# A prologue in another order: weight norms on TensorE, row scalings on GpSimd, row statistics by sums and squares

## The chip, the core and the metric

The kernel runs on one core of a Trainium2 chip. Its engines are TensorE (matrix products, with weight loads beside them), VectorE, ScalarE and GpSimd; SyncE only issues transfers. The metric is the device time of one execution in microseconds (us).

## The reference

Four blocks of 512 rows of 512 values (x) go through two gated steps.

```python
x = x + tanh(g_xattn[0]) * xattn(layernorm(x), ctx_2048)
x = x + tanh(g_ffn[0]) * moe(layernorm(x), Wg, w1, w2)
```

The first step quantises the normalised rows in blocks of 1x128 and the context in blocks of 128x128 to an 8-bit float and back (divide by the block's largest magnitude, round, multiply again), and multiplies the two, per block of rows. The second is a mixture of experts: logits of 8 experts for each of 2048 rows, the best two of each row, at most 640 rows for an expert; each expert computes relu(rows @ w1) @ w2 with w1 of 512x2048 and w2 of 2048x512, and the results are added to the rows with the softmax weights.

## The kernel before, in words

A long prologue computes the first step, the second norm, the choice of experts and the first expert's row list. A loop over eight experts follows, in which TensorE multiplies without a break; w1 and w2 are split into a high and a low half of 16 bits, and each product has three passes.

The prologue works on four blocks b of four tiles m of 128 rows. Each engine has its own list of steps, written out by hand in the order in which they are issued; engines run their lists in order and wait for one another through semaphores. VectorE takes the statistics of a block (`row_stats`), the reciprocal root (`row_root`, by `refine`), the scales of the row blocks (`row_scales`), the largest magnitudes of the context (`context_top`, `context_most`, `context_scales`), and rounds: `round_rows(b, h)` for half a block of rows and `round_context(b)` for a context, two steps each (`snap_to`, L1250, and `snap_back`, L1254). ScalarE centres (`centre`), scales (`up`, `down`, 128 columns at a time, L898) and takes magnitudes; GpSimd scales whole contexts (L414) and takes the low halves of normalised rows (`low_rows`, L438). TensorE turns the rows (`turn_x`), multiplies (`attend`, L553), and VectorE adds the product to the rows (`residual`, L1272) and takes their statistics (L1276). ScalarE normalises, TensorE turns again and computes logits (`router`, L581). `choose`, `place`, `first_places` and `first_onehots` find the first expert's rows, `first_rows` writes their list (row_next, L1391), and GpSimd gathers the rows (L466), which TensorE turns for the first expert.

Beside this the first expert's weights are scaled: ScalarE squares w1 and w2 with a running sum (`square`, L947), TensorE adds over partitions (`sums`), VectorE and ScalarE make a power of two (`first_norm`, `norm_root`, `first_scale`); ScalarE writes w1's high half (`split_w1`) and VectorE its low half (`low_w1`, L1350).

The lists are ahead of the loop in the text of each engine; the loop's code starts with `expert`.

## Time and profile before

| | us |
|---|---|
| median of 3 runs (879.48 to 882.71) | 882.15 |
| profiled execution | 880.33 |
| its span, first to last instruction | 878.6 |
| busy in the span: TensorE, VectorE, ScalarE, GpSimd | 809.0, 606.6, 365.2, 235.3 |
| first product of the first expert starts | 172.07 |

The span is cut into what lies ahead of the expert loop and the loop. A busy time says how long an engine had instructions under way; the idle time ahead of an instruction and what ended it say whom it waited for. Two engines that get into each other's way show as one instruction that is longer than others of its form.

### The profile page before, as it was taken

Reading aid. Unit: us, or ns where it says so; the run is one execution under the profiler, and the core shown is the slowest. Engines: PE = TensorE matmul, PEld = TensorE weight load, DVE = VectorE, ACT = ScalarE, POOL = GpSimd, SP = SyncE. Lnnn points to the kernel's source line nnn. Section 1 sums busy time; section 2 is a strip of 40 time slices with the busy share of each in tenths; the row PEclk is TensorE's granted clock in tenths of the full one; section 3 lists DMA queues with packets and bytes.
Section 4 is the critical chain, followed back from the end, with each engine's and each line's share of the span. In section 5 each row is a group of like instructions: output and inputs, shape, how many; then the busy total and the mean of one; then the engine's idle time right before and its main releaser. Section 6 shows DMA issues by size and latency. Waiting matters only on the chain.

```text
span 878.6 us, 12028 instructions
## 1 busy us (share of the span) xinstructions
PE 809.0 (92%) x4249; PEld 385.9 (44%) x4250; DVE 606.6 (69%) x988; ACT 365.2 (42%) x587; POOL 235.3 (27%) x208
## 2 busy tenths in 40 slices
PE   0287999599999999999999999999999999999996
PEld 0133558344444444444444444444444444444442
DVE  6999768877486786778677567856785678565430
ACT  4798996444223440434142414240434043414310
POOL 2232332676343033203310332033203320232010
PEclk9999987599999999999999999999999999999998
DMA  8600733585295259436742665266525743512000
GB/s 305 271 0 1 262 122 143 140 283 98 73 242 202 95 120 281 125 121 133 244 143 95 134 226 154 95 126 233 155 95 112 248 152 99 111 56 62 1 25 24
DMA packets 79305, 123.16 MB, mean 140 GB/s; under 512 B 43406, under 2 KB 43422, under 8 KB 75184
## 3 DMA queue, kind: packets, MB, share of 16 engines
q1 hardware_dynamic: 68080, 93.33, 34.2%
q0 software_dynamic: 10912, 29.50, 12.3%
q8 instruction: 15, 0.25, 0.1%
q14 instruction: 10, 0.08, 0.0%
q10 hardware_dynamic: 288, 0.00, 0.0%
HBM read 96.52 MB, written 18.95 MB: 131 GB/s over the span
## 4 chain that ended last, share of the span: by engine, by line
PE 79%; DVE 11%; ACT 3%; issue 2%; DMA 2%; POOL 1%; SPq 0%; POOLq 0%; DVEq 0%; ACTq 0%
PE mm L843 38%; PE mm L773 36%; PE mm L813 2%; ACT region L898 1%; PE mm L752 1%; PE mm L553 1%; DVE region L1212 1%; DVE region L1223 1%; DMA w_stage<-in_ctx 1%; DVE region L1254 1%; DVE region L1250 1%; PE mm L581 1%; DVE region L1272 1%; DVE bn L1276 1%; DMA region<-x_split,row_next 1%
## 5 line engine op out<-in xcount | busy, mean ns | idle before, releaser
L843 PE MATMUL mm<-region,w_split 128*128 128x512 f16 x1536 | 334.7, 381 | 1.8 <-ACT region L995 1.8
L773 PE MATMUL mm<-region 128*128 128x512 f16 x1536 | 335.8, 379 | 0.0
L843 PEld LDWEIGHTS mm<-region,w_split 128*128 128x128 f16 x1536 | 150.5, 98 | 184.7 <-issue 4.6
L773 PEld LDWEIGHTS mm<-region 128*128 128x128 f16 x1536 | 148.6, 98 | 181.5 <-issue 4.2
L1128 ACT ACTIVATE region<-mm 128x512 f16<-128x512 f32 x128 | 76.4, 597 | 309.5 <-PE mm L843 309.5
L1553 DVE SCALAR_TENSOR_TENSOR region<-mm,region 128x512 f16<-128x512 f32 x128 | 88.5, 691 | 104.8 <-ACT region L1128 104.8
L479 POOL DMA_INDIRECT out<-region,back_now x40 | 63.9, 1598 | 169.5 <-DVE region L1566 141.3
L1556 DVE SCALAR_TENSOR_TENSOR region<-w_stage,w_scale,region 128x512 f16<-128x512 f32 x128 | 96.1, 751 | 0.0
L1131 ACT ACTIVATE region<-w_stage,w_scale 128x512 f16<-128x512 f32 x128 | 91.1, 712 | 0.0
L1341 DVE TENSOR_REDUCE top<-w_stage 128x1 f32<-128x512 f32 x112 | 75.9, 678 | 1.3 <-DMA w_stage<-in_L_ffn_w 1.3
L1350 DVE SCALAR_TENSOR_TENSOR w_split<-w_stage,w_scale,w_split 128x2048 f16<-128x2048 f32 x32 | 73.7, 2348 | 1.7 <-DVE region L1582 1.7
L466 POOL DMA_INDIRECT region<-x_split,row_next x40 | 41.8, 1045 | 103.6 <-issue 89.9
L1566 DVE SCALAR_TENSOR_TENSOR region<-mm,gate_now,region 128x512 f32<-128x512 f32 x32 | 24.0, 749 | 64.9 <-PE mm L773 64.7
L1345 DVE TENSOR_REDUCE top<-w_stage 128x1 f32<-128x2048 f32 x28 | 62.6, 2276 | 0.0
L456 POOL PARTITION_ALL_REDUCE peak_all<-peak x14 | 5.1, 362 | 212.4 <-DVE peak L1321 212.3
L883 ACT ACTIVATE w_split<-w_stage,w_scale 128x2048 f16<-128x2048 f32 x32 | 61.6, 1991 | 0.0
L1139 ACT ACTIVATE region<-mm 128x512 f16<-128x512 f32 x32 | 19.2, 599 | 99.7 <-PE mm L752 59.8
L1571 DVE SCALAR_TENSOR_TENSOR region<-mm,region 128x512 f16<-128x512 f32 x32 | 22.1, 691 | 48.0 <-ACT region L1139 48.0
L472 POOL DMA_INDIRECT region<-out,row_next x40 | 42.9, 1072 | 30.9 <-DMA out<-region,back_now 19.8
L898 ACT ACTIVATE region<-region 128x128 f32<-128x128 f32 x128 | 38.8, 389 | 4.4 <-DVE region L1217 4.3
L497 POOL DMA_INDIRECT lists<-notes,goals x32 | 31.8, 994 | 13.4 <-issue 8.9
L529 PE MATMUL xT_ps<-region 128*16 128x128 f32 x4 | 1.4, 352 | 26.6 <-POOL marks L409 16.2
(195 smaller groups left out, 592.4 us busy)
## 6 DMA issues: line engine op xcount, KB each, us to landing
w_stage<-in_L_ffn_w SPq DMA_DIRECT2D x64, 1024.0 KB, 6.1
x_split<-region SPq DMA_DIRECT2D x8, 512.0 KB, 3.6
out<-region SPq DMA_DIRECT2D x4, 1024.0 KB, 7.4
region<-in_x SPq DMA_DIRECT2D x3, 1024.0 KB, 14.0
w_stage<-in_ctx SPq DMA_DIRECT2D x2, 1024.0 KB, 10.5
region<-in_ctx SPq DMA_DIRECT2D x2, 1024.0 KB, 14.4
region<-in_x SPq DMA_DIRECT2D x4, 256.0 KB, 5.7
region<-x_split,row_next POOLq DMA_INDIRECT x40, 4.8
```

Of the source, the lines that this page charges most:

```text
L479: pool.indirect_dma_start(out_rows, bass.IndirectOffsetOnAxis(ap=back_now[:, s:s + 1], axis=0), acc[:, s, :], None, bounds_check=S - 1, oo ...
L773: mm = pe.matmul(mm2[s % 2][:, :], hidden[:, hh, f, s * P:(s + 1) * P], w2_split[:, wh, f, :], start=(f == 0 and hh + wh == 0), stop=(f == ...
L843: mm = pe.matmul(products(f), w1_split[:, wh, k, f * P:(f + 1) * P], xT[:, xh * KD + k, 0:WIDE], start=(k == 0 and wh + xh == 0), stop=(k ...
L883: nc.scalar.activation(w1_split[:, 0, k, :], w1_stage[:, k, :], ACT.Copy, scale=w_scale[:, 0:1]).then_inc(q["w1_hi"], 1)
L898: last = nc.scalar.activation(xq[b % 2][:, j * P:(j + 1) * P], xq[b % 2][:, j * P:(j + 1) * P], ACT.Copy, scale=scales[:, b, j:j + 1])
L1128: nc.scalar.activation(hidden[:, 0, f, 0:WIDE], products(f), ACT.Relu).then_inc(q["hidden_hi"], 1)
L1131: nc.scalar.activation(w2_split[:, 0, f, :], w2_stage[:, f, :], ACT.Copy, scale=w_scale[:, 1:2]).then_inc(q["w2_hi"], 1)
L1341: return V.tensor_reduce(top1[:, i:i + 1], part, X, ALU.max, apply_absolute_value=True)
L1345: return V.tensor_reduce(top2[:, k:k + 1], w2_stage[:, WF * k:WF * (k + 1), :].rearrange("p f d -> p (f d)"), X, ALU.max, apply_absolute_v ...
L1350: V.scalar_tensor_tensor(w1_split[:, 1, k, :], w1_stage[:, k, :], w_scale[:, 0:1], w1_split[:, 0, k, :], ALU.mult, ALU.subtract).then_inc( ...
L1553: V.scalar_tensor_tensor(hidden[:, 1, f, 0:WIDE], products(f), 0.0, hidden[:, 0, f, 0:WIDE], ALU.max, ALU.subtract).then_inc(q["hidden_don ...
L1556: V.scalar_tensor_tensor(w2_split[:, 1, f, :], w2_stage[:, f, :], w_scale[:, 1:2], w2_split[:, 0, f, :], ALU.mult, ALU.subtract).then_inc( ...
```

## The change

Only the prologue changes. The squares of w1 and w2 go from ScalarE to TensorE: `gram` multiplies 128x128 pieces of a weight (its upper 16 bits) by themselves, and VectorE adds up the diagonal (`first_norm`); the root of the norm is taken by halving the exponent's bits. The second norm's statistics no longer come from `bn_stats`: the residual gives a row sum (`accum_out`), `norm_mean` makes the mean of it, and ScalarE squares the centred rows (`square_rows`). Most scalings of rows go from ScalarE to GpSimd, by halves up (`rows_up`) and by tiles down (`rows_down`); `low_rows` of blocks 0, 2 and 3 are there by halves, of block 1 on VectorE. The context's scaling up of block 0 goes from VectorE to GpSimd; up of block 2 and down of block 3 go from GpSimd to ScalarE. Small operations are merged (`inverse_root`, signs and constants folded in). x block 0 comes in one transfer. The order of all lists is new.

```diff
         @block.sync
         def _(sp):
             for b in range(B):
-                if b == 0:
-                    for m in range(MT):
-                        sp.dma_start(x_all[:, m, :], x_t[:, m, :]).then_inc(x0_in[m], 16)
-                else:
-                    sp.dma_start(x_all[:, b * MT:(b + 1) * MT, :], x_t[:, b * MT:(b + 1) * MT, :]).then_inc(x_in[b], 16)
+                sp.dma_start(x_all[:, b * MT:(b + 1) * MT, :], x_t[:, b * MT:(b + 1) * MT, :]).then_inc(x_in[b], 16)
                 sp.dma_start(ctx[b].rearrange("p (k n) -> p k n", k=KD), ctx_t[b]).then_inc(ctx_in_sem[b], 16)
...
         @block.gpsimd
         def _(pool):
-            pool.dma_start(wg_sb[:, :, :], wg_t).then_inc(q["consts_in"], 16)
-            for t, v in ((ident32, 0.0), (ident16, 0.0), (before, 0.0), (ones16, 1.0), (ones32, 1.0), (lower_e, 0.0),
-                         (warm, 1.0), (spare, 0.0), (zeros, 0.0)):
+            for t, v in ((eps4, 4.0 * EPS), (eps_row, 4.0 * D * D * EPS), (unit448, 1.0 / FP8_MAX), (ident32, 0.0), (ones32, 1.0), (ident16, 0.0),
+                         (before, 0.0), (ones16, 1.0), (lower_e, 0.0), (spare, 0.0), (zeros, 0.0)):
                 last = nc.gpsimd.memset(t[:], v)
             last.then_inc(q["const_base"], 1)
             pool.wait_ge(q["const_base"], 1)
-            pool.dma_start(lists_flat, zeros[:, :]).then_inc(q["zeros_in"], 16)
...
-            def rows_by_blocks(b, scales):
-                parts = xq[b % 2].rearrange("p (j n) -> p j n", n=P)
-                return nc.gpsimd.tensor_tensor(parts, parts, scales.unsqueeze(2).broadcast_to([P, MT * KD, P]), ALU.mult)
-
-            def rows_up(b):
+            def rows_up(b, h):
                 pool.wait_ge(q["x_up_ready"], b + 1)
-                rows_by_blocks(b, x_up[:, b, :]).then_inc(x_upped[b], 2)
-
-            def rows_down(b):
-                pool.wait_ge(q["x_rounded"], 2 * b + 2)
-                rows_by_blocks(b, x_deq[:, b, :]).then_inc(xq_ready[b], MT)
-
-            def low_rows(b):
-                pool.wait_ge(q["xn_hi"], 2 * b + 2)
-                nc.gpsimd.tensor_tensor(xn_split[:, :, 1, :], xn[:, :, :], xn_split[:, :, 0, :],
-                                        ALU.subtract).then_inc(split_ready[b], 2)
-
-            nc.gpsimd.tensor_tensor(warm[:, 0:1], warm[:, 1:2], warm[:, 1:2], ALU.mult)
+                half = xq[b % 2][:, 2 * h * D:(2 * h + 2) * D].rearrange("p (j n) -> p j n", n=P)
+                scales = x_up[:, b, 2 * h * KD:(2 * h + 2) * KD].unsqueeze(2).broadcast_to([P, 2 * KD, P])
+                nc.gpsimd.tensor_tensor(half, half, scales, ALU.mult).then_inc(x_upped[b], 1)
+
+            def rows_down(b, ms):
+                for m in ms:
+                    pool.wait_ge(q["x_rounded"], 2 * b + m // 2 + 1)
+                    tile = xq[b % 2][:, m * D:(m + 1) * D].rearrange("p (j n) -> p j n", n=P)
+                    scales = x_deq[:, b, m * KD:(m + 1) * KD].unsqueeze(2).broadcast_to([P, KD, P])
+                    nc.gpsimd.tensor_tensor(tile, tile, scales, ALU.mult).then_inc(xq_ready[b], 1)
+
+            def low_rows(b, h):
+                half = slice(2 * h, 2 * h + 2)
+                pool.wait_ge(q["xn_hi"], 2 * b + h + 1)
+                nc.gpsimd.tensor_tensor(xn_split[:, half, 1, :], xn[:, half, :], xn_split[:, half, 0, :],
+                                        ALU.subtract).then_inc(split_ready[b], 1)
+
+            context_up(0)
+            rows_down(0, [0, 1])
+            context_down(0)
+            rows_down(0, [2, 3])
             context_up(1)
...
             context_down(2)
             context_up(3)
-            low_rows(0)
-            context_down(3)
-            low_rows(1)
-            low_rows(2)
+            low_rows(0, 0)
+            rows_down(2, [2])
+            low_rows(0, 1)
...
+            def gram(j, k):
+
+                pe.wait_ge((w1_in, w2_in)[j][k], 16)
+                need(pe, q["sums_read"], j)
+                data = (w1_stage[:, k, :], w2_stage[:, WF * k:WF * (k + 1), :].rearrange("p f d -> p (f d)"))[j]
+                tops = data.bitcast(BF16).rearrange("p (c t) -> p c t", t=2)[:, :, 1]
+                for c in range(NF):
+                    piece = tops[:, c * P:(c + 1) * P]
+                    mm = pe.matmul(gram_ps, piece, piece, start=(k == 0 and c == 0), stop=(k == KD - 1 and c == NF - 1),
+                                   skip_group_check=True)
+                mm.then_inc(q["grammed"], 1)
+
             def sums(j):
 
-                pe.wait_ge(q["squared"], (j + 1) * KD)
-                pe.matmul(sums_ps[j], ones32, squares[:, j, :], start=True, stop=True).then_inc(q["summed"], 1)
+                pe.wait_ge(q["squared"], j + 1)
+                pe.matmul(sums_ps, ones32[:, :], squares[:, j:j + 1], start=True, stop=True,
+                          skip_group_check=True).then_inc(q["summed"], 1)
...
             turn_tops(0)
             spread_tops(0)
+            turn_x(0, [0, 1])
             turn_tops(1)
+            gram(0, 0)
             spread_tops(1)
+            gram(0, 1)
+            attend(0, [0, 1])
...
-            def square(j, k):
-
-                act.wait_ge((w1_in, w2_in)[j][k], 16)
-                need(act, q["squared"], j * KD + k)
-                data = (w1_stage[:, k, :], w2_stage[:, WF * k:WF * (k + 1), :].rearrange("p f d -> p (f d)"))[j]
-                nc.scalar.activation(unread, data, ACT.Square, accum_out=squares[:, j, k:k + 1]).then_inc(q["squared"], 1)
...
-            def norm_root(j):
-                act.wait_ge(q["norm_in"], j + 1)
-                nc.scalar.activation(norms[:, j:j + 1], norms[:, j:j + 1], ACT.Sqrt).then_inc(q["norm_out"], 1)
...
             def root(g):
                 tiles = slice(*NORMS[g])
-                act.wait_ge(q["var2"], g + 1)
-                nc.scalar.activation(std_b[:, tiles], var_eps2[:, tiles], ACT.Sqrt).then_inc(q["std2_ready"], 1)
+                act.wait_ge(q["row_squared"], NORMS[g][1])
+                nc.scalar.activation(std_b[:, tiles], row_square[:, tiles], ACT.Sqrt, bias=eps_row[:, 0:1],
+                                     scale=4.0 * D).then_inc(q["std2_ready"], 1)
+
+            def square_rows(i):
+
+                act.wait_ge(q["mean2"], norm_of(i) + 1)
+                need(act, q["row_squared"], i - 1)
+                nc.scalar.activation(unread[:, i % 2, :], x_all[:, i, :], ACT.Square, bias=neg_mean[:, i:i + 1],
+                                     accum_out=row_square[:, i:i + 1]).then_inc(q["row_squared"], 1)
...
-            def refine(ch, var, start, work, result):
-
-                ch.step(V.reciprocal(work, start))
-                ch.step(V.tensor_tensor(work, var, work, ALU.mult))
-                ch.step(V.tensor_tensor(work, start, work, ALU.add))
-                ch.step(V.reciprocal(work, work))
-                ch.step(V.tensor_scalar(result, work, 2.0, None, ALU.mult))
+            def inverse_root(var, twice_root, work, result):
+
+                prep.step(V.reciprocal(work, twice_root))
+                prep.step(V.scalar_tensor_tensor(work, var, EPS, work, ALU.add, ALU.mult))
+                prep.step(V.scalar_tensor_tensor(work, twice_root, 0.25, work, ALU.mult, ALU.add))
+                prep.step(V.reciprocal(result, work))
...
-                prep.step(V.tensor_scalar(x_safe, x_top, ACT_EPS, None, ALU.max))
-                V.tensor_scalar(x_deq[:, b, :], x_safe, -1.0 / FP8_MAX, None, ALU.mult)
-                prep.step(V.reciprocal(x_top, x_safe))
-                V.scalar_tensor_tensor(x_up[:, b, :].rearrange("p (m k) -> p m k", m=MT), top, FP8_MAX, by_row,
-                                       ALU.mult, ALU.mult).then_inc(q["x_up_ready"], 1)
+                if b == 0:
+                    dve.wait_ge(q["const_base"], 1)
+                prep.step(V.scalar_tensor_tensor(x_deq[:, b, :], x_top, ACT_EPS, unit448[:, :], ALU.max, ALU.mult))
+                prep.step(V.reciprocal(x_top, x_deq[:, b, :]))
+                V.tensor_tensor(x_up[:, b, :].rearrange("p (m k) -> p m k", m=MT), top, by_row,
+                                ALU.mult).then_inc(q["x_up_ready"], 1)
 
...
+                V.tensor_tensor(c_most_diag, ident32[0:JC, 0:JC], c_most[:, 0:1].broadcast_to([JC, JC]),
+                                ALU.mult).then_inc(q["ctop_diag"], 1)
 
...
                     V.scalar_tensor_tensor(x_tile(b, m), prod[(b * MT + m) % len(prod)], tanhs[:, 0:1], x_tile(b, m),
-                                           ALU.mult, ALU.add).then_inc(q["prod_read"], 1)
-                    dve.wait_ge(q["prod_read"], b * MT + m + 1)
-                    alone(dve, q["rows_new"])
-                    last = V.bn_stats(bn2[:, b % 2, m, :], x_tile(b, m))
-                prep.step(last)
-
-            def norm_var(g):
-                i0, i1 = NORMS[g]
-                for i in range(i0, i1):
-                    last = V.bn_aggr(mv2[:, i, :], bn2[:, i // MT % 2, i % MT, :])
-                prep.step(last)
-                V.tensor_scalar(var_eps2[:, i0:i1], mv2[:, i0:i1, 1], EPS, None, ALU.add).then_inc(q["var2"], 1)
+                                           ALU.mult, ALU.add,
+                                           accum_out=row_sum[:, b * MT + m:b * MT + m + 1]).then_inc(q["prod_read"], 1)
+
+            def norm_mean(g):
+                tiles = slice(*NORMS[g])
+                dve.wait_ge(q["prod_read"], NORMS[g][1])
+                V.tensor_scalar(neg_mean[:, tiles], row_sum[:, tiles], -1.0 / D, None, ALU.mult).then_inc(q["mean2"], 1)
 
...
                 tiles = slice(*NORMS[g])
                 dve.wait_ge(q["std2_ready"], g + 1)
-                refine(prep, var_eps2[:, tiles], std_b[:, tiles], std2_b[:, tiles], rstd_b[:, tiles])
-                V.scalar_tensor_tensor(shift[:, tiles], mv2[:, tiles, 0], -1.0, rstd_b[:, tiles], ALU.mult,
-                                       ALU.mult).then_inc(q["norm_scale"], 1)
+                dve.wait_ge(q["mean2"], g + 1)
+                prep.step(V.reciprocal(std2_b[:, tiles], std_b[:, tiles]))
+                prep.step(V.scalar_tensor_tensor(std2_b[:, tiles], row_square[:, tiles], D * EPS, std2_b[:, tiles], ALU.add,
+                                                 ALU.mult))
+                prep.step(V.scalar_tensor_tensor(std2_b[:, tiles], std_b[:, tiles], 0.25 / D, std2_b[:, tiles], ALU.mult,
+                                                 ALU.add))
+                prep.step(V.reciprocal(rstd_b[:, tiles], std2_b[:, tiles]))
+                V.tensor_tensor(shift[:, tiles], neg_mean[:, tiles], rstd_b[:, tiles], ALU.mult).then_inc(q["norm_scale"], 1)
 
...
             def first_norm(j):
 
+                dve.wait_ge(q["grammed"], (j + 1) * KD)
+                V.scalar_tensor_tensor(on_diagonal, gram_ps, 1.0, ident32[:, :], ALU.mult, ALU.mult,
+                                       accum_out=squares[:, j:j + 1]).then_inc(q["squared"], 1)
+
...
@@ -1456,94 +1447,94 @@
                 ch.end()
 
             row_stats(0)
+            context_top(0)
             row_root(0)
-            context_top(0)
```

GpSimd, from the end of its constants on (L414 scales a whole context, L438 is `low_rows` of a block; region and w_stage hold rows and contexts). Before:

```order
L441 TENSOR_TENSOR region<-region 128x1
L414 TENSOR_TENSOR w_stage<-w_stage,region 128x2048 x2
L414 TENSOR_TENSOR region<-region 128x2048
L414 TENSOR_TENSOR w_stage<-w_stage,region 128x2048
L414 TENSOR_TENSOR region<-region 128x2048 x2
L438 TENSOR_TENSOR region<-region 128x4x512
L414 TENSOR_TENSOR region<-region 128x2048
L438 TENSOR_TENSOR region<-region 128x4x512 x2
```

After, up to block 2 (L428 is `rows_up` of a half block, L435 `rows_down` of a tile):

```order
L414 TENSOR_TENSOR w_stage<-w_stage,region 128x2048
L435 TENSOR_TENSOR region<-region 128x512 x2
L414 TENSOR_TENSOR w_stage<-w_stage,region 128x2048
L435 TENSOR_TENSOR region<-region 128x512 x2
L414 TENSOR_TENSOR w_stage<-w_stage,region 128x2048
L428 TENSOR_TENSOR region<-region 128x1024 x2
L435 TENSOR_TENSOR region<-region 128x512 x2
L414 TENSOR_TENSOR w_stage<-w_stage,region 128x2048
L428 TENSOR_TENSOR region<-region 128x1024
L435 TENSOR_TENSOR region<-region 128x512 x2
L428 TENSOR_TENSOR region<-region 128x1024
L435 TENSOR_TENSOR region<-region 128x512 x2
```

Ten operations on whole blocks have become 34, most of them halves and tiles that stand between two whole contexts.

VectorE around the fourth block's statistics and a scale of the second norm (L1194 and L1197 statistics, L1272 residual, L1276 its statistics, L1180 to L1290 the scale). Before:

```order
L1194 BN_STATS bn<-region 128x6 x4
L1197 BN_AGGR mv<-bn 128x2 x4
L1200 TENSOR_SCALAR neg_mean<-mv 128x4
L1201 TENSOR_SCALAR var_eps<-mv 128x4
L1272 SCALAR_TENSOR_TENSOR region<-mm_1,tanhs,region 128x512
L1276 BN_STATS bn<-region 128x6
L1180 RECIPROCAL std_b<-std_b 128x4
L1181 TENSOR_TENSOR std_b<-var_eps,std_b 128x4
L1182 TENSOR_TENSOR std_b<-std_b 128x4
L1183 RECIPROCAL std_b<-std_b 128x4
L1184 TENSOR_SCALAR rstd_b<-std_b 128x4
L1290 SCALAR_TENSOR_TENSOR shift<-mv,rstd_b 128x4
```

After (L1211 and L1213 the context's scales, L1170 and L1174 statistics, L1231 and L1235 the rounding of a half block, L1266 to L1272 the scale):

```order
L1211 TENSOR_SCALAR region<-xT_ps 128x16
L1213 RECIPROCAL region<-region 128x16
L1170 BN_STATS bn<-region 128x6 x4
L1174 BN_AGGR mv<-bn 128x2 x4
L1231 SCALAR_TENSOR_TENSOR region<-w_split,region 128x1024
L1235 SCALAR_TENSOR_TENSOR region<-w_split,region 128x1024
L1266 RECIPROCAL std_b<-std_b 128x4
L1267 SCALAR_TENSOR_TENSOR std_b<-row_square,std_b 128x4
L1269 SCALAR_TENSOR_TENSOR std_b<-std_b 128x4
L1271 RECIPROCAL rstd_b<-std_b 128x4
L1272 TENSOR_TENSOR shift<-neg_mean,rstd_b 128x4
```

The statistics of the residual are gone from there, and a rounding stands between the fourth block's statistics and the scale.

VectorE near the end of the prologue (`first_places`, `first_onehots` for the first expert's list, `low_rows` at L1296, `choose` from L1361). Before:

```order
L1373 SCALAR_TENSOR_TENSOR slot_now<-mm_0,region 128x8
L1375 SCALAR_TENSOR_TENSOR slot_now<-mm_0,slot_now 128x8
L1385 TENSOR_SCALAR region<-slot_iota,slot_now 128x640 x8
L1296 TENSOR_TENSOR region<-region 128x2x512 x2
L1373 SCALAR_TENSOR_TENSOR slot_now<-mm_0,region 128x4
L1375 SCALAR_TENSOR_TENSOR slot_now<-mm_0,slot_now 128x4
L1385 TENSOR_SCALAR region<-slot_iota,slot_now 128x640 x4
L1361 TENSOR_TENSOR region<-region 128x256
```

After (L1376 is `first_onehots`, L1283 the diagonal of the Gram product, L1337 `low_w1`, L1363 `first_places`, L1290 begins the scale of w2):

```order
L1376 TENSOR_SCALAR region<-slot_iota,slot_now 128x640 x5
L1283 SCALAR_TENSOR_TENSOR region,squares<-marks_ps,region 128x128
L1337 SCALAR_TENSOR_TENSOR w_split<-w_stage,w_scale,w_split 128x2048
L1376 TENSOR_SCALAR region<-slot_iota,slot_now 128x640 x2
L1363 SCALAR_TENSOR_TENSOR slot_now<-mm_0,region 128x4
L1365 SCALAR_TENSOR_TENSOR slot_now<-mm_0,slot_now 128x4
L1376 TENSOR_SCALAR region<-slot_iota,slot_now 128x640
L1290 TENSOR_SCALAR unit<-marks_ps 128x1
```

`low_rows` of block 3 has left VectorE there, and the last low part of w1, which came after the row list, stands ahead of it.

## Rows read from the trace of the kernel before

**Rows 1.** Two stretches of the span; engines by busy time and instructions, TensorE clock, DMA.
```profile
0.00:172.07 172.07, 112.58 (x624) 71.36 (x626) 143.47 (x305) 131.06 (x255) 53.90 (x42) 0.88 0.42 155
172.07:878.60 706.53, 696.40 (x3625) 314.58 (x3625) 463.13 (x684) 234.16 (x332) 181.44 (x167) 0.99 0.48 137
```

**Rows 2.** Chain of waits, end of the prologue: start us, us, what.
```profile
158.54 0.17 DVE row_next L1391
...
163.70 5.46 DMA region<-x_split,row_next
...
172.07 40.89 PE mm L843 x180
```

**Rows 3.** Groups by form, first 172 us: line, engine, operation, tiles, count | busy, mean ns | idle.
```profile
L898 ACT ACTIVATE region<-region 128x128 f32<-128x128 f32 x128 | 38.8, 389 | 4.4 <-DVE region L1217 4.3
...
L947 ACT ACTIVATE w_split<-w_stage 128x2048 bf16<-128x2048 f32 x8 | 15.2, 1902 | 0.1
...
L414 POOL TENSOR_TENSOR region<-region 128x2048 f32<-128x2048 f32 x4 | 14.4, 3610 | 37.1 <-DVE region L1238 19.3 <-DVE region L1254 17.8
L438 POOL TENSOR_TENSOR region<-region 128x2048 f16<-128x2048 f32 x3 | 12.7, 4243 | 18.7 <-ACT region L982 18.7
...
L1272 DVE SCALAR_TENSOR_TENSOR region<-mm,tanhs,region 128x512 f32<-128x512 f32 x16 | 12.0, 748 | 7.8 <-PE mm L553 7.4
...
L1276 DVE BATCH_NORM_STATS2 bn<-region 128x6 f32<-128x512 f32 x16 | 11.1, 695 | 2.8 <-DVE region L1272 2.7
...
L1254 DVE SCALAR_TENSOR_TENSOR region<-w_split,region 128x1024 f32<-128x1024 bf16 x8 | 9.8, 1225 | 0.3
...
L1350 DVE SCALAR_TENSOR_TENSOR w_split<-w_stage,w_scale,w_split 128x2048 f16<-128x2048 f32 x4 | 9.1, 2346 | 0.0
...
L1250 DVE SCALAR_TENSOR_TENSOR region<-w_split,region 128x2048 f32<-128x2048 bf16 x2 | 4.6, 2288 | 0.0
```

**Rows 4.** TensorE, timeline: start us, us, line, operation, tiles, count.
```profile
131.85 0.96 PE L581 MATMUL xT_ps<-wg_sb,region 128*128 128x8 f32 x8
...
133.13 3.60 PE L553 MATMUL mm<-region 128*128 128x512 f32 x8
...
145.83 3.56 PE L581 MATMUL mm<-wg_sb,region 128*128 128x8 f32 x16
...
165.99 1.03 PE L632 MATMUL mm<-ident,region 128*128 128x128 f16 x8 [1.81 <-DMA region<-x_split,row_next]
```

**Rows 5.** VectorE, timeline: start us, us, line, operation, tiles [idle before it].
```profile
11.33 2.29 DVE L1223 TENSOR_REDUCE region<-w_stage 128x16 f32<-128x2048 f32 x1 [0.20 <-DMA w_stage<-in_ctx]
...
45.74 0.88 DVE L1200 TENSOR_SCALAR neg_mean<-mv 128x4 f32<-128x4 f32 x1
...
99.64 1.23 DVE L1254 SCALAR_TENSOR_TENSOR region<-w_split,region 128x1024 f32<-128x1024 bf16 x1
...
115.06 1.75 DVE L1284 TENSOR_SCALAR var_eps<-mv 128x4 f32<-128x4 f32 x1
...
139.25 0.34 DVE L1181 TENSOR_TENSOR std_b<-var_eps,std_b 128x1 f32<-128x1 f32 x1
```

**Rows 6.** GpSimd, timeline.
```profile
42.99 3.61 POOL L414 TENSOR_TENSOR w_stage<-w_stage,region 128x2048 f32<-128x2048 f32 x1 [6.73 <-DVE w_stage L1254]
...
100.24 4.56 POOL L438 TENSOR_TENSOR region<-region 128x2048 f16<-128x2048 f32 x1 [4.13 <-ACT region L982]
113.17 3.61 POOL L414 TENSOR_TENSOR region<-region 128x2048 f32<-128x2048 f32 x1 [8.37 <-DVE region L1254]
...
135.48 4.09 POOL L438 TENSOR_TENSOR region<-region 128x2048 f16<-128x2048 f32 x1 [10.41 <-ACT region L982]
145.56 0.38 POOL L487 PARTITION_ALL_REDUCE spare<-spare  x1 [5.99 <-issue]
...
161.09 0.95 POOL L466 DMA_INDIRECT region<-x_split,row_next  x1 [0.30 <-issue]
...
163.70 3.01 POOL L466 DMA_INDIRECT region<-x_split,row_next  x1 [0.30 <-issue]
```

508 lines of the change are left out of this document (241 added, 267 removed).

## Prediction

> **What bounds the kernel now.** I read the two stretches first: the expert loop starts with TensorE's first expert product at 172.07, and the 706.5 us behind it are TensorE work at full clock [rows 1]. The change leaves that loop's code alone, so its worth is the shift of the 172.07. Next the chain of waits back from there: the row list is written at 158.54, the fourth gather of rows lands at 169.16, transposes and copies end at 172.07 [rows 2]. Then the groups of the prologue by form: VectorE 143 us busy of 172, ScalarE 131, TensorE 113, GpSimd 54 [rows 1, 3]. VectorE is the long queue. The last attention product ends at 136.73 [rows 4], and 22.0 us later the row list is there. Last I looked at what GpSimd and VectorE do to each other where their instructions overlap [rows 5, 6].
>
> **What VectorE is spared.** Of 16 residual tiles each loses its statistics pass, 0.70 and 0.16 of a wait behind it: 13.8 us [rows 3]. The five variance steps (0.5 each) go. Some 30 small operations of 0.17 [rows 2] go out of the two norms and the scales: 5 us. One scaling of a whole context block (2.3, like a rounding step of that size) leaves for GpSimd. Together 23 us of 143. A running sum in the residual is added: between nothing and 0.2 each; I take 0, since it replaces a pass of 0.70.
>
> **What ScalarE is spared.** Of 128 scalings by a 128-wide block (0.30 each, 38.8 in all) 48 stay; eight squares of 1.9 go [rows 3]; 16 squares of 512 come, between 0.48 (a quarter of 1.9) and 0.8; I take 0.65. Net 29 us less, and ScalarE is not the engine that the walk below waits for.
>
> **What TensorE gets.** 128 Gram pieces. Eight 128x128 transposes in f16 took 1.03 us [rows 4] at the lower clock level, so a piece is bounded by 0.06 and 0.13: 8 to 17 us. I take 0.12 for the first four groups and 0.06 for the others; TensorE has idle time for the first, and in the tail they cost 2 us.
>
> **What GpSimd gets.** Now: seven whole-block scalings at 3.61 and three row differences at 4.24, 38 us [rows 3] (the three scalings that are not in that row have the same length and read w_stage). Afterwards: six of 3.61 (21.7), six halves at 1.85 (11.1), sixteen quarters at 0.95 (15.2), six half differences at 2.1 (12.6), by size from the same rows: 60.6 us. On GpSimd alone that would fit.
>
> **Where it does not fit.** Rows show that the two engines shut each other out. VectorE's 128x4 tensor_scalar, some 0.17 elsewhere, took 0.88 and ended with GpSimd's scaling of 42.99 + 3.61; another took 1.75 and ended with the one of 113.17; a 128x1 tensor_tensor ended with GpSimd at 139.57 [rows 5, 6]. The other way round, a GpSimd difference that began inside VectorE's rounding step of 99.64 took 4.56 instead of 4.09, and a gather's issue that met the low part of w1 (two inputs in SBUF) took 3.01 instead of 0.95 [rows 3, 5, 6]. Reductions, statistics and the residual (one input in PSUM) ran beside GpSimd at their usual time. So I let every VectorE operation with two SBUF inputs, and every plain tensor_scalar from SBUF, wait for a GpSimd operation under way to its end, and the reverse, whoever asked first going first. The kernel before has such a GpSimd operation seven plus three times, mostly beside reductions and residuals. The changed one has 34, and its rounding steps (1.22 and 2.29 [rows 3]), root steps, low parts and one-hots are all of the excluded kind.
>
> The Trainium skill, "SBUF — State Buffer", section "Who interferes with whom", puts it the same way: a VectorE instruction with two SBUF inputs contends with a GpSimd instruction that reads SBUF, for the whole instruction. It covers the small scalar_tensor_tensor steps too; if only the forms that the rows show collided, these steps (7 us of waits below) would pass, and the time would be 881.
>
> **The walk**, VectorE's queue in its new order, all us. (1) To 39.2: context 0 is in at 11.3 [rows 5]; maxima 2.2, root 0.8, transposes 1.0, block 0's scales 3.1 and the context's 0.5 make 18.9. Block 1's statistics 2.8, the next maxima 2.2 and the first half's rounding 2.5 make 26.4. Context 0's two rounding steps then have a GpSimd quarter (0.95) between them and end at 32.0; TensorE's transpose of the next context's maxima stands behind the second quarter (to 33.9), and the small product that follows waits for GpSimd's whole-block scaling, 32.9 to 36.5. The second half of the rows is rounded at 39.2. TensorE starts its first attention at 39.2 behind two Gram groups. (2) From 39.2 to 107.2 VectorE is never free: 51.5 us of work (second and third blocks' scales, statistics, rounding; eight residuals; the fourth block's statistics and scales), 16.2 us of waits for GpSimd and 0.3 of hand-overs. These are 1.3 and 2.4 in the roots of blocks 1 and 2; 1.0 between the rounding steps of context 1; 1.1 before the first means; 1.2 at block 2's first half; 2.4 in the first norm's scale, where three small steps meet three GpSimd operations in turn; 0.4; 2.9 at block 2's second half; 3.5 in the second norm's scale. Block 3's scales thus come at 107.2. (3) GpSimd then raises block 3 in two halves, with context 3's rounding steps waiting 1.1 and 1.9 among them; with a residual ahead, 0.75 + 1.1 + 2.29 + 1.9 + 2.29 make 115.5. Residual 0.75, rounding 2.45, low part 1.2, GpSimd's quarter 0.95: TensorE, which has waited from 117.0, gets its tile at 120.8 and is at 125.6 after a transpose, one attention product (3.6 [rows 4]) and a transpose. Four attention products with their transposes (16.4) end at 142.0, which is 5.3 later than 136.73. (4) From there the kernel before took 22.0. New in that stretch on VectorE: three low parts of w1 at 2.3 (6.9, which today lie behind the row list), and two waits of 2.1 for the last GpSimd differences in front of one-hots. Gone: the choice over the first eight tiles (four passes of 512 at 0.7 and two small ones, 3.2), a low part pair (2.4) and the last statistics (1.2). 22.0 + 6.9 + 4.2 - 6.8 = 26.3. The row list is written at 168.3 instead of 158.7 (+9.6).
>
> **Behind the row list** the way to 172.07 gets shorter by 2.06: the fourth gather no longer meets a low part of w1 (3.01 - 0.95). GpSimd must be free in time: its last difference ends about 161.3, the 5.99 us that it stood idle before the first reduction across partitions [rows 6] and 0.38 make 167.7, just covered; where VectorE's tail is quicker, this becomes what is late.
>
> Sum: +9.6 - 2.06 = +7.5. The profiled execution took 880.33, so 887.9 in its terms; the median of the runs shown is 1.8 above it. I forecast 889.
>
> Both ends of what no row shows. If the two engines never waited for each other beyond what they do now, all waits go: 2.3 + 1.0 in part (1), 16.2, 3.0 and 4.2, so 26.7: the row list at 141.6, 17.1 earlier, and 880.33 - 17.1 - 2.06 = 861.2 at the best. TensorE, which would then have no idle time between its products, gives back some of that (an estimate: one attention product, 3.6): 865. At the other end the clock: a router tile takes 0.96 at the clock's higher level and 1.78 (3.56 for two) at the lower, which the mean grant of 0.88 in the prologue includes [rows 1, 4]. The last four routers run at the lower one already now; if the four before them do as well, with the Gram groups and transposes between, 3.3 + 2 + 1 come on top, and latencies that I set to 0.05 come to 2 or 3 over some 50 hand-overs: 897.
>
> **Rivals.** First, the other side: the engines pass each other. The new lists put a step where it is ready if nobody waits, TensorE's with hardly a gap; by the sum above it is 865. It decides where fewer than 19.2 of the 26.7 us of waits (17.1 + 2.06) come true: below that the kernel is faster at all, and by more than can be told below 14.8. Against it stand the five rows of shut-out [rows 5, 6]; for it, that none of them shows a whole-block scaling and a 128x1024 rounding step colliding in full. Second: only part collides, the small steps slip through between GpSimd's operations, 7 us less than in my walk: 881, which cannot be told from no change. For it: the one small step that the rows catch lost only 0.18 [rows 5]. Third: the waits are as walked, but GpSimd, not VectorE, is last at the row list, because the differences of block 3 are now last in its queue, ahead of its 5.99 of idle time; if ScalarE's high half of block 3 is 4 later than walked, gathers start 3 later: 892.
>
> **How the numbers follow.** Forecast with the third rival (884 to 898): 0.53. Part collides (876 to 885): 0.24. No collisions (861 to 876): 0.23. A difference of 0.5% (4.4 us) is about what a measurement of this kernel can tell from none. Faster gets the 0.23 of the last case and 0.05 of the middle; no change 0.16 of the middle and 0.04 of the first; slower the 0.49 left there and 0.03: 0.28, 0.20, 0.52. The range 866 to 898 leaves out about a tenth on either side; the likeliest case's own range is 884 to 898.
>
> **What would show it.** Right: the first expert product of TensorE near 180; VectorE's rounding steps well above 1.22 and 2.29 in the mean, and small root steps of 1 to 2 us that end with a GpSimd operation; GpSimd's quarters above 0.95; the scales of block 3 near 107, the last attention product ending near 142, the row list near 168. Wrong: rounding steps at today's mean while GpSimd is busy twice as long (then 865); or the first expert product before 168 with VectorE waiting on TensorE. An expert loop that is not 706.5 long would make the whole argument wrong, since I put all of the change ahead of it.

## The result and the profile after

The changed kernel takes 888.2 us (median; 886.2 to 890.2), the kernel before 880.4 in the same rounds: the ratio is 1.0084, with a 95% interval of 1.0069 to 1.0100. It is slower, by 7.4 us (880.4 x 0.0084). The profiled execution took 887.4, its span 885.7, against 878.6 before.

Two stretches of the changed kernel, as in [rows 1], cut at TensorE's first expert product (columns: busy us and instructions of TensorE, its weight loads, VectorE, ScalarE, GpSimd; granted clock; DMA share; GB/s):

```profile
0.00:177.66 177.66, 127.18 (x752) 86.58 (x754) 146.73 (x269) 105.15 (x190) 91.68 (x69) 0.84 0.42 153
177.66:885.70 708.04, 696.10 (x3625) 314.34 (x3625) 461.81 (x679) 234.17 (x332) 178.00 (x165) 0.99 0.48 136
```

The prologue got 5.6 longer, the loop 1.5. ScalarE lost 26 of its 131 us, TensorE and GpSimd got 15 and 38. VectorE, which was to be spared 23, is busy 3 us more: what it was spared came back as waiting inside its instructions, which makes these longer.

That shows in the groups of the first 178 us, which answer to [rows 3] (line, engine, operation, tiles, count; busy us, mean ns; idle time ahead and what ended it):

```profile
L435 POOL TENSOR_TENSOR region<-region 128x512 f32<-128x512 f32 x16 | 27.4, 1727 | 22.1 <-DVE region L1235 22.1
L428 POOL TENSOR_TENSOR region<-region 128x1024 f32<-128x1024 f32 x6 | 14.3, 2400 | 9.9 <-DVE region L1193 9.9
L1235 DVE SCALAR_TENSOR_TENSOR region<-w_split,region 128x1024 f32<-128x1024 bf16 x8 | 12.3, 1542 | 0.3
L608 PE MATMUL marks_ps<-w_stage 128*128 128x128 bf16 x128 | 12.1, 271 | 0.0
L1376 DVE TENSOR_SCALAR region<-slot_iota,slot_now 128x640 f16<-128x640 f16 x16 | 9.0, 615 | 0.2
L1235 DVE SCALAR_TENSOR_TENSOR region<-w_split,region 128x2048 f32<-128x2048 bf16 x2 | 6.2, 3081 | 0.1
L1269 DVE SCALAR_TENSOR_TENSOR std_b<-std_b 128x4 f32<-128x4 f32 x3 | 3.2, 1057 | 0.1
L1161 DVE SCALAR_TENSOR_TENSOR std<-mv,std 128x4 f32<-128x4 f32 x4 | 3.1, 787 | 0.1
```

The second rounding step of 1024 columns takes 1.54 in the mean where it took 1.23, that of 2048 columns 3.08 where it took 2.29; root steps of 128x4 take 0.79 and 1.06 in the mean. GpSimd's quarters, costed at 0.95, take 1.73.

Single instructions, from VectorE's timeline (start us, us, ..., [idle before it]) and GpSimd's, which answer to [rows 5, 6]:

```profile
59.05 2.10 DVE L1161 SCALAR_TENSOR_TENSOR std<-mv,std 128x4 f32<-128x4 f32 x1
...
95.63 2.04 DVE L1269 SCALAR_TENSOR_TENSOR std_b<-std_b 128x4 f32<-128x4 f32 x1
...
102.42 0.17 DVE L1193 TENSOR_TENSOR region<-region,rstd 128x16 f32<-128x16 f32 x1
...
147.40 0.17 DVE L1363 SCALAR_TENSOR_TENSOR slot_now<-mm,region 128x8 f32<-128x8 f32 x1 [2.17 <-PE mm L628]
...
154.20 4.40 DVE L1376 TENSOR_SCALAR region<-slot_iota,slot_now 128x640 f16<-128x640 f16 x2
...
166.00 0.17 DVE L1382 TENSOR_SCALAR row_next<-marks_ps 128x5 int32<-128x5 f32 x1 [0.24 <-PE marks_ps L640]
...
187.72 0.69 DVE L1324 TENSOR_REDUCE top<-w_stage 128x1 f32<-128x512 f32 x1 [3.88 <-DMA w_stage<-in_L_ffn_w]
```

```profile
57.53 3.60 POOL L414 TENSOR_TENSOR w_stage<-w_stage,region 128x2048 f32<-128x2048 f32 x1
...
95.53 2.12 POOL L440 TENSOR_TENSOR region<-region 128x1024 f16<-128x1024 f32 x1
...
152.72 5.71 POOL L440 TENSOR_TENSOR region<-region 128x1024 f16<-128x1024 f32 x2 [5.48 <-ACT region L988]
```

The root step of 59.05 ends at 61.15, GpSimd's scaling of 57.53 at 61.13; the step of 95.63 ends at 97.67, the difference of 95.53 at 97.65. The two one-hots of 154.20 (0.39 each elsewhere) end at 158.60, GpSimd's two differences at 158.43. Over all such instructions of VectorE, each less its length where it meets nothing (the means of run e2 below, 0.17 for a small step, 0.39 for a one-hot), these waits come to about 24 us.

TensorE, as in [rows 4]:

```profile
134.32 3.64 PE L570 MATMUL mm<-region 128*128 128x512 f32 x8
...
177.66 9.32 PE L849 MATMUL mm<-region,w_split 128*128 128x512 f16 x36 [1.55 <-ACT region L1001]
189.06 33.84 PE L849 MATMUL mm<-region,w_split 128*128 128x512 f16 x156 [2.07 <-DVE region L1544]
```

The last attention product ends at 137.96 (before 136.73), the instruction that writes the row list starts at 166.00 (before 158.54), the first expert product at 177.66. Then something that [rows 1] did not hold: TensorE stands still for 2.07 in the first expert, behind VectorE, whose maxima of the next expert's w1 (187.72) wait 3.88 for their load. Before, they waited 1.27. SyncE's issue of that load and VectorE's wait before, then SyncE's issue after:

```profile
173.58 2.36 SPq L334 DMA_DIRECT2D w_stage<-in_L_ffn_w  x4
179.99 0.69 DVE L1341 TENSOR_REDUCE top<-w_stage 128x1 f32<-128x512 f32 x1 [1.27 <-DMA w_stage<-in_L_ffn_w]
```

```profile
178.46 2.27 SPq L332 DMA_DIRECT2D w_stage<-in_L_ffn_w  x4
```

### The profile page after: what moved, and what is told of

The parts are those of the page before. It is cut to its first block, busy times and chain, and to the rows that moved or that the text cites. A ratio compares the mean times of both kernels' runs of the same rounds, so it can differ in the third digit from the quotient of the medians.

```text
span 885.7 us, 12191 instructions
## 1 busy us (share of the span) xinstructions
PE 823.3 (93%) x4377; PEld 400.9 (45%) x4378; DVE 608.5 (69%) x948; ACT 339.3 (38%) x522; POOL 269.7 (30%) x233
## 4 chain that ended last, share of the span: by engine, by line
PE 81%; DVE 10%; DMA 3%; issue 3%; POOL 2%; ACT 0%; SPq 0%; POOLq 0%; DVEq 0%; ACTq 0%
PE mm L849 36%; PE mm L779 36%; PE mm L570 2%; PE mm L819 2%; PE mm L758 1%; DVE region L1231 1%; PE xT_ps L596 1%; DMA w_stage<-in_ctx 1%; POOL region L435 1%; DMA w_stage<-in_L_ffn_w 1%; DVE region L1376 1%; DVE bn L1170 1%; DVE region L1199 1%; DVE region L1187 1%; PE mm L559 1%
## 5 line engine op out<-in xcount | busy, mean ns | idle before, releaser
L1337 DVE SCALAR_TENSOR_TENSOR w_split<-w_stage,w_scale,w_split 128x2048 f16<-128x2048 f32 x32 | 73.9, 2347 | 1.7 <-DVE region L1573 1.7
L483 POOL DMA_INDIRECT region<-x_split,row_next x40 | 38.7, 968 | 92.0 <-issue 92.0
L489 POOL DMA_INDIRECT region<-out,row_next x40 | 40.5, 1012 | 31.6 <-DMA out<-region,back_now 20.5
L435 POOL TENSOR_TENSOR region<-region 128x512 f32<-128x512 f32 x16 | 27.4, 1727 | 22.1 <-DVE region L1235 22.1
L559 PE MATMUL mm<-region 128*128 128x128 f32 x64 | 12.0, 325 | 20.6 <-POOL region L435 20.6
```

The costliest lines, as they stand in the source:

```text
L489: pool.indirect_dma_start(acc[:, s, :], None, out_rows, bass.IndirectOffsetOnAxis(ap=row_next[:, s:s + 1], axis=0)).then_inc(acc_got[s], 16)
L1337: V.scalar_tensor_tensor(w1_split[:, 1, k, :], w1_stage[:, k, :], w_scale[:, 0:1], w1_split[:, 0, k, :], ALU.mult, ALU.subtract).then_inc( ...
```

## The experiments

My theory: GpSimd's scalings and differences and VectorE's instructions with two SBUF inputs shut each other out, and that eats what the change spares. Rivals: only large instructions collide; the engines merely share a rate; the new order, TensorE or ScalarE sets the end; GpSimd is late by itself.

**e1_pairs: the forms by themselves.** For each form of VectorE instruction:

```diff
+ (rounding, 4, None) ...            # alone
+ (rounding, 4, scaling) ...         # beside two GpSimd scalings of 128x2048
+ (rounding, 4, g) for g in (difference, counting, filling, by_one)
+ (onehot, 4, g) for g in (counting, by_one)
```

> A kernel that computes nothing of the reference: ten forms of VectorE instruction run alone, then each beside two GpSimd scalings of 128x2048 of some 3.6 us back to back, then the rounding form beside four other GpSimd instructions. My theory (the two engines shut each other out for whole instructions): the rounding step (1.2 alone), the one-hot and the 128x4 steps (0.17 alone) end with a GpSimd scaling, so that one of each series takes 2 to 4 us, and a scaling that meets them takes over 3.6; the residual form with one input in PSUM, the statistics and the maxima keep their length within 0.1. The rounding form with its magnitude in PSUM keeps it too. Rival (the engines share a rate, none is shut out): every form gets longer by one common factor, 1.2 to 1.5, and none by a whole scaling.

VectorE's timeline, series of four or six. Up to 38.90 alone: rounding (L55), copy (L72), one-hot (L75), 128x4 with two inputs (L78), reciprocal (L84). Then beside two scalings: rounding, rounding with its magnitude in PSUM (L58), maxima (L68), copy, one-hot, 128x4 with two inputs and with one (L81), reciprocal. The last three: rounding beside two iotas (an iota writes counting numbers and reads nothing) and beside two memsets of 128x2048, and one-hots beside two iotas.

```profile
13.63 4.63 DVE L55 SCALAR_TENSOR_TENSOR rows<-mags,rows 128x1024 f32<-128x1024 bf16 x4 [13.63 <-ACT mag_ps L133]
...
33.47 2.50 DVE L72 COPY rows<-rows 128x1024 f32<-128x1024 f32 x4
36.12 1.27 DVE L75 TENSOR_SCALAR hot<-slots,four 128x640 f16<-128x640 f16 x4 [0.15 <-DVE rows L72]
37.55 0.53 DVE L78 SCALAR_TENSOR_TENSOR fours<-four 128x4 f32<-128x4 f32 x6 [0.15 <-DVE hot L75]
...
38.90 0.50 DVE L84 RECIPROCAL fours<-four 128x4 f32<-128x4 f32 x6
39.95 11.09 DVE L55 SCALAR_TENSOR_TENSOR rows<-mags,rows 128x1024 f32<-128x1024 bf16 x4 [0.56 <-DVE fours L84]
51.21 4.62 DVE L58 SCALAR_TENSOR_TENSOR rows<-mag_ps,rows 128x1024 f32<-128x1024 f32 x4 [0.18 <-DVE rows L55]
...
73.10 4.60 DVE L68 TENSOR_REDUCE tops<-rows 128x8 f32<-128x1024 f32 x4 [4.82 <-POOL count L89]
80.40 9.36 DVE L72 COPY rows<-rows 128x1024 f32<-128x1024 f32 x4 [2.70 <-POOL count L89]
89.94 8.01 DVE L75 TENSOR_SCALAR hot<-slots,four 128x640 f16<-128x640 f16 x4 [0.18 <-DVE rows L72]
98.14 7.39 DVE L78 SCALAR_TENSOR_TENSOR fours<-four 128x4 f32<-128x4 f32 x6 [0.18 <-DVE hot L75]
105.70 7.40 DVE L81 TENSOR_SCALAR fours<-four 128x4 f32<-128x4 f32 x6 [0.18 <-DVE fours L78]
113.28 0.50 DVE L84 RECIPROCAL fours<-four 128x4 f32<-128x4 f32 x6 [0.17 <-DVE fours L81]
...
129.27 4.63 DVE L55 SCALAR_TENSOR_TENSOR rows<-mags,rows 128x1024 f32<-128x1024 bf16 x4 [0.18 <-DVE rows L55]
134.07 4.63 DVE L55 SCALAR_TENSOR_TENSOR rows<-mags,rows 128x1024 f32<-128x1024 bf16 x4 [0.18 <-DVE rows L55]
...
151.17 4.50 DVE L75 TENSOR_SCALAR hot<-slots,four 128x640 f16<-128x640 f16 x4 [0.79 <-POOL count L102]
```

No common factor: a form either keeps its length (magnitude in PSUM, maxima, reciprocal, statistics, residual) or its series gets longer by most of both scalings (6.5 to 6.9 of 7.2). Six 128x4 steps of 0.53 in all take 7.39, so small steps do not slip through: the first ends at 101.74 with the first scaling (98.12 + 3.61), the second at 105.31 with the second (101.68 + 3.61). After each of these scalings VectorE gets one step through, and the next scaling goes in front of the one after. Copies and one-hots with a single SBUF input collide as well. An iota or a memset on GpSimd hinders no rounding step.

The Trainium skill, "SBUF — State Buffer", section "Who interferes with whom", says so in its list of consequences: two SBUF inputs contend with a GpSimd instruction that reads SBUF, not with one that only writes. These rows agree (11.09 beside scalings, 4.63 beside iotas).

One-hots fare otherwise: four of them, with one SBUF input, take 4.50 beside two iotas for 1.27 alone, so they are held up by a GpSimd instruction that only writes as well.

**e2_tiny: GpSimd's scalings cut short.**

```diff
- return nc.gpsimd.tensor_tensor(parts, parts, scales.unsqueeze(2).broadcast_to([P, JC, P]), ALU.mult)
+ first = parts[:, :, 0:1]
+ return nc.gpsimd.tensor_tensor(first, first, scales.unsqueeze(2), ALU.mult)
```

(and the same in the rows' two steps)

> The changed kernel with GpSimd's 28 scalings done on the first of each 128 columns only (the six differences stay): the other columns stay unscaled. My theory: VectorE's waits for GpSimd, some 20 us, go, and with them GpSimd's own 3.6 us on the way to each context; 856 to 868, rounding steps at 1.2 and 2.3 in the mean, the first expert product near 155. Rival (the new order of the lists, TensorE's clock or ScalarE sets the end): within 6 us of the changed kernel, 882 or more.

It took 979. That is not comparable: rows that stay unscaled are routed otherwise, and the loop has other work (TensorE 901 us busy instead of 823). Its prologue has the same instructions; one group and TensorE's first expert product:

```profile
L1236 DVE SCALAR_TENSOR_TENSOR region<-w_split,region 128x1024 f32<-128x1024 bf16 x8 | 9.8, 1225 | 0.3
```

```profile
161.00 43.93 PE L850 MATMUL mm<-region,w_split 128*128 128x512 f16 x192 [1.46 <-ACT region L1002]
```

The rounding step is back at 1.225 and the first product comes 16.7 earlier (177.66 - 161.00). So GpSimd's scalings, their waits and their own time together, cost 16.7; I expected 155 for the product. Part of the 24 us of waits covers other idle time: VectorE now waits 9.7 for attention products instead of 7.6, and the tail's 4.4 for the differences is still there.

**e3_rows_act: the rows' scalings on ScalarE again.**

```diff
+ up(1, 0)                 # ScalarE, ahead of each row_mag(b, h)
  row_mag(1, 0)
+ down(0, [0, 1])          # ScalarE, ahead of the copy that needs it
  copy_turned(0, [0, 1])
- rows_up(1, 0) ... rows_down(3, range(MT))    # GpSimd
```

> The changed kernel with the rows scaled by ScalarE again, each step just ahead of the one that needs it: 112 scalings of 0.30, 34 us more for ScalarE; GpSimd keeps six whole-block scalings and six differences. My theory: about two thirds of VectorE's waits go (rounding steps near 1.3), ScalarE is as full as in the kernel before, and what VectorE is spared shows: 868 to 880. Rival (GpSimd's waits were cheap, ScalarE's queue is what binds when it has the rows): 888 to 900.

902.6, ratio 1.0268 (1.0251 to 1.0285): a miss, on the rival's side and beyond its 900. VectorE's waits in the first 192 us (us in total, times, longest):

```profile
DVE region L1253 <- PE mm L556: 14.7, 4, 8.2
DVE region L1231 <- ACT w_split L904: 8.7, 2, 7.2
...
DVE region L1231 <- ACT w_split L923: 3.8, 1, 3.8
```

The waits for GpSimd inside the steps went down (a rounding step of 2048 takes 2.29 instead of 3.08, one of 1024 1.45 instead of 1.54), and 12.5 for ScalarE and 7 more for TensorE came. In these lists ScalarE cannot carry the rows: its magnitudes stand behind the scalings.

**e4_early_w1: the stall in the first expert.**

```diff
  for b in range(B):
+     if b == B - 1:
+         load_w1(1, 0)
      store_split(b, 0)
```

(the loop then loads w1 two experts ahead, and VectorE waits once for the row stores)

> The changed kernel with the loads of the second expert's w1 sent off ahead of the last block's row stores instead of behind the fifth gather. My theory of the 1.5 us that the loop got longer: the maxima of that w1 stood ahead of the second half of the first expert's products in VectorE's queue and waited 3.9 us for the load; with it landed early the loop is 706.5 again and the kernel 1 to 2 us faster, 886 to 887. Rival (the load collides with the gathers or the stores of the rows): no gain or 1 to 3 us slower.

887.8, ratio 1.0104 (1.0087 to 1.0121): no gain that can be told. The trace shows both sides. GpSimd's first gather and TensorE's first product:

```profile
168.79 1.19 POOL L487 DMA_INDIRECT region<-x_split,row_next  x1 [1.44 <-DMA x_split<-region]
```

```profile
179.10 36.28 PE L853 MATMUL mm<-region,w_split 128*128 128x512 f16 x160 [1.47 <-ACT region L1005]
```

The stall of 2.07 is gone and the loop is 705.5 long (884.6 - 179.1) instead of 708.0. But 4 MB of w1 held up the row stores, the first gather waited 1.44 for them though the row list was there at 166.22, and the first product came 1.4 later.

**e5_w1_squares and e6_psum_steps: the small steps alone.** e5 only makes room (one PSUM bank); e6 then holds one operand of the small steps in that bank.

```diff
- gram(0, 0) ... gram(0, 3)            # e5, TensorE
+ square(0) ... square(3)              # e5, ScalarE, w1 only
- std2 = sb("std2", [P, MT], F32)      # e6
+ std2, x_top, c_most = spot[:, 0:MT], spot[:, 16:16 + JC], spot[0:JC, 80:81]   # spot = marks_ps[:, 3 * P:4 * P]
+ std2_p, rstd_p = spot[:, 32:32 + NT], spot[:, 48:48 + NT]                     # first two norms
```

> One part undone: the squares of w1 (four of 128x2048, 1.9 each) on ScalarE again, put into its two idle stretches of 7 us before block 1's magnitudes; w2's stay Gram products. It is also the base for the next run, since it leaves one PSUM bank idle until the last blocks. My theory: TensorE made w1's Gram pieces in its idle time and ScalarE makes the squares in its own, so within 2 us of the changed kernel. Rival (the pieces delay the first attention products): 2 to 5 us faster.

> The run before this one, with one operand of the 128x4 and 128x16 steps of VectorE (the four roots and scales of blocks, two of the norms' scales, the context's diagonal) held in PSUM; nothing is moved. In the pairs, instructions with one input in PSUM were never shut out. My theory (exclusion costs time on VectorE's queue): of 11 us of waits in these steps about 9.5 go, the next rounding step meets some of the same GpSimd instructions again: 4 to 9 us faster than the run before this one, roots' steps at 0.2 each. Rival (VectorE would only wait later, for GpSimd's result): less than 2 us.

e5: 889.9, ratio 1.0097 (1.0081 to 1.0114), so w1's Gram products were about worth what they cost. e6: 880.7, ratio 0.9997 (0.9983 to 1.0010): 9.2 us less than e5 for the place of an operand. No instruction changed its engine or its turn in its list; two short reciprocals were added. The steps that took 0.79 in the mean take 0.17, and the last attention product ends at 129.2 (125.57 + 3.64):

```profile
L1170 DVE SCALAR_TENSOR_TENSOR marks_ps<-mv,marks_ps 128x4 f32<-128x4 f32 x4 | 0.7, 166 | 0.1
```

```profile
125.57 3.64 PE L572 MATMUL mm<-region 128*128 128x512 f32 x8
```

TensorE's first expert product and VectorE's wait for the next w1, first in e5, then in e6:

```profile
177.12 8.16 PE L847 MATMUL mm<-region,w_split 128*128 128x512 f16 x30 [1.49 <-ACT region L1006]
...
DVE top L1337 <- DMA w_stage<-in_L_ffn_w: 6.0, 1, 6.0
```

```profile
169.76 10.18 PE L847 MATMUL mm<-region,w_split 128*128 128x512 f16 x36 [1.46 <-ACT region L1006]
...
DVE top L1339 <- DMA w_stage<-in_L_ffn_w: 2.8, 1, 2.8
```

This is the run that shows exclusion as the cause: the waits of these steps alone (some 11 us in the changed kernel, each less 0.17) are more than the whole loss of 7.4, and the first product comes 7.4 earlier without them (177.12 - 169.76). The two profiled executions differ by 11.8; the other 4.4 lie in the loop (712.1 and 707.6 long), mostly in the wait for w1's load, and no run shows that the operands' place changed that wait.

**e7_tail: the tail.**

```diff
- gram(1, 0), gram(1, 1), place(0)      # TensorE
+ place(0), gram(1, 0), gram(1, 1)
- low_rows(3, 0), low_rows(3, 1)        # GpSimd
+ low_rows(3, 0), low_rows(3, 1)        # VectorE, behind first_onehots(6, 8)
```

> The changed kernel with two things moved in the tail: TensorE makes the places of the first tiles ahead of the first two Gram groups of w2 (VectorE waited 2.2 for them), and the last block's two differences are VectorE's (2 x 1.2) instead of GpSimd's, so that two one-hots no longer wait 3.7 in all. My theory: 2.2 + 3.7 - 2.4, so 2.5 to 4 us faster than the changed kernel, 884 to 886. Rival (GpSimd or ScalarE sets the row list): no gain.

886.2, ratio 1.0064 (1.0049 to 1.0078): 1.8 better, less than expected, and not clear of noise, since the interval overlaps that of the changed kernel. In the trace the stretch from the last attention product to the row list is 1.4 shorter (136.18 to 163.01, 26.8 for 28.2). VectorE, and GpSimd beside it:

```profile
144.12 2.04 DVE L1374 TENSOR_SCALAR region<-slot_iota,slot_now 128x640 f16<-128x640 f16 x1
```

```profile
143.86 2.13 POOL L440 TENSOR_TENSOR region<-region 128x1024 f16<-128x1024 f32 x1 [8.56 <-ACT region L986]
```

The 2.17 for the places are gone, but the first one-hot, that much earlier, now meets block 2's last difference and waits 1.65 (2.04 - 0.39).

**e8_bn_stats: the second norm's statistics as before.**

```diff
- accum_out=row_sum[:, b * MT + m:b * MT + m + 1]).then_inc(q["prod_read"], 1)
+ ).then_inc(q["prod_read"], 1)
+ last = V.bn_stats(bn2[:, b % 2, m, :], x_tile(b, m))
- square_rows(0) ... square_rows(15)    # ScalarE
```

> One part undone: the second norm's statistics by VectorE's statistics pass again (16 passes of 0.70 and a wait of 0.16 behind each, five variance steps), no squares of rows on ScalarE. My theory (VectorE's queue is the path from 39 to 138): 9 to 14 us slower than the changed kernel, 897 to 902. Rival (VectorE has slack between its waits for GpSimd, and the squares on ScalarE stood in the way of the norm's scale): within 4 us of it.

893.6, ratio 1.0150 (1.0130 to 1.0171): 5.8 slower than the changed kernel (0.0066 of 880), less than the 9 to 14 that I expected. In these lists the new statistics pay, by less than the 13.8 us of passes that they replace.

**e10_old_sums and e11_old_sums_gram: the statistics in the old lists.** The kernel before with the row sums and ScalarE's squares alone, then with w1's Gram products too.

```diff
  # the kernel before
+ accum_out=row_sum[:, b * MT + m:b * MT + m + 1]
- last = V.bn_stats(bn2[:, b % 2, m, :], x_tile(b, m))
+ square_rows(0) ... square_rows(3)     # ScalarE, ahead of root(0), and so for each root
- square(0, 0) ... square(0, 3)         # e11: w1 on TensorE
```

> The kernel before, its lists and its engines, with one part of the change alone: the second norm's statistics by row sums in the residual and squares on ScalarE ahead of each root. VectorE loses 16 passes of 0.86 and five variance steps, some 16 us; ScalarE gets 16 squares of 0.9, 14 us. If VectorE's queue alone is the path there: 866 to 872. If ScalarE, busy 75 of the 80 us from 40 to 120, takes its place: 876 to 884. I take 876, since the squares of the first two blocks fall into that stretch.

> The run before this one, with w1's squares (four of 1.9 on ScalarE) as Gram products on TensorE, put into its idle places before and among the first attention products. If ScalarE had become the path, 4 to 8 us faster than the run before this one; if VectorE still is, within 1.5 us of it. In neither does GpSimd do more than in the kernel before, so that no wait for it is added: if the scalings on GpSimd are what the change lost by, this run is faster than the kernel before, 868 to 876.

890.5, ratio 1.0119 (1.0103 to 1.0134), and 892.2, 1.0143 (1.0119 to 1.0168): both misses. e10's waits of VectorE:

```profile
DVE std_b L1312 <- ACT std_b L963: 18.5, 4, 7.4
DVE region L1299 <- PE mm L555: 17.5, 6, 5.8
```

VectorE waits 18.5 for ScalarE's second roots (the kernel before: 4.2): squares that stand behind a full ScalarE list come late. So the parts of the change hang together: the statistics pay only with ScalarE relieved of the scalings, and the scalings cost the waits. With Gram's 7.6 us of relief the two intervals overlap. In e11's trace VectorE still waits 18.7 for the second roots, and ScalarE waits 5.9 for VectorE ahead of a magnitude, a wait that e10 does not have, so most of the relief seems to have become idle time. Why it did not reach the roots stays open.

**e9_three: a version that beats both.** e6, e7's moves, and of w1 only the first quarter early.

```diff
+ load_w1(1, 0, [0])              # ahead of the last block's row stores
+ load_w1(1, 0, range(1, KD))     # behind the fifth gather
```

> The run with the small steps' operands in PSUM, with the two moves of the tail, and the second expert's first quarter of w1 (1 MB) loaded ahead of the last row stores, its other three quarters in the place they had. My theory (the three are independent): 880.7, less 1.8 of the tail, less 1 to 2.5 for TensorE's stall in the first expert: 876 to 878, which would be ahead of the kernel before. Rival (with VectorE quicker, GpSimd's reduction across partitions or the stores set the gathers): 880 or more.

876.2, ratio 0.9958 (0.9944 to 0.9972). TensorE's first product comes at 168.41, the loop behind it takes 705.9 (874.3 - 168.4).

## Why the prediction was right, and where it was not

The forecast was 889 and slower; 888.2 was measured. Against the profiled execution the sum said +7.5, and the span grew by 7.1. Point by point:

- *VectorE spared 23, waits 26.7.* Right in kind, in place and nearly in size. The waits come to about 24, and VectorE's busy time without them is 20.7 below the kernel before (143.5 against 146.7 - 24). In the stretch from 39.2 to block 3's scales I walked 16.2; the instructions there, each less its usual length, give 14.8: roots 1.3 and 1.9 (walked 1.3 and 2.4), first means 1.1 (1.1), first norm 2.2 (2.4), block 2's second half 2.7 (2.9), second norm 3.3 (3.5).
- *Every two-input step collides, however small.* e1 and e6 show it. The second rival (small steps slip through, 881) is out. I had priced it at 7, while my own walk holds 9.6 of such waits (1.3 + 2.4 + 2.4 + 3.5), and the same steps show 8.8.
- *The last attention product at 142.0.* It ended at 137.96: +1.2 against before, not +5.3. The step that failed is the length of the walk: it began 1.9 early (37.28 for 39.2), its waits were 1.4 short, and its hand-overs and work about as much again; block 3's scales came at 102.6, not 107.2. The runs also scatter here: e4 and e7 have the same lists on VectorE, TensorE and GpSimd up to there and end at 137.0 and 136.2.
- *The tail of 26.3.* It took 28.2 (137.96 to the row list's end at 166.17). I had named 2 us of Gram products in the tail and not put them into the sum; VectorE waits 2.17 for the places behind them. The waits at the one-hots were 3.6 (4.40 less 0.77) for 4.2.
- *The row list +9.6.* It came +7.5: the two errors above partly cancel.
- *Behind the row list -2.06.* -1.9 (11.66 from list to first product, 13.53 before). The fourth gather's issue took 0.95.
- *GpSimd free just in time (third rival).* Its reduction ended at 164.8, 1.2 ahead of the row list.
- *The loop unchanged at 706.5.* Wrong by 1.5, a fifth of the loss, and I had said that this would overturn the argument. It did not, but a step was missing: I had no term for the load of the next w1. e4 shows that this load was the cause of the stall. It was not issued late: 0.80 behind the first product (178.46), before 1.51 (173.58). But VectorE could use it only 9.3 after its issue (187.72), where before it took 6.4 (179.99). Why it took longer is not shown; the wait for it also differs between runs that do not touch it (3.88 here, 6.0 in e5, 2.8 in e6).
- *ScalarE 29 less, a running sum at nothing.* 26: a square of 512 took 0.71 and the reading of its sum 0.19, where I took 0.65. Reading the residual's sum took 0.08 of VectorE, 1.3 for the 16 tiles.
- *Gram 8 to 17 us.* 12.1 (L608). GpSimd 60.6 for its new work: 78.5 busy, since its instructions wait too (27.4 + 15.2 + 14.4 + 14.3 + 7.2); unhindered a quarter takes 1.04.
- *The first rival (no collisions, 865).* e2's first product is 11.1 ahead of before (172.07 - 161.00), which with an unchanged loop gives 869. The waits for the differences are still in it, some 4 us at the one-hots alone, but GpSimd's scalings themselves are not, so it stands near the bound without testing it.

## What to carry to other kernels

Work moved to GpSimd is free only beside VectorE instructions that it does not shut out: count, per GpSimd instruction, the copies and one-hots that will be queued beside it and, where it reads SBUF, the steps with two SBUF inputs, and charge a small step with up to the whole length. Before moving such work back, try to put one operand of the small steps into a PSUM bank that TensorE leaves alone: here the median fell by 9.2 us with no change of order, and the first product came 7.4 earlier. And price a change as a whole: the statistics were worth 5.8 us in the new lists and cost some 10 in the old ones (0.0119 of 880).
